# Feed-forward weights in four loads, attention sums in separate rounds, and new step orders in a fused cross-attention and feed-forward kernel

## The diff under test

Four parts. The load of the feed-forward weights (8 rows of 128 x 1024 in float16) becomes four loads of two rows each with a semaphore each, issued at four places of GpSimd's list. The two rounds r of `attend` become steps of their own, so that other products can stand between them. The last group's second round writes to another pair of PSUM banks, and its output is copied in two halves. The orders of the lists of all engines are new; the number of products is unchanged. In the lists below only what the text speaks of is kept.

```diff
+LAST = len(GROUPS) - 1
+FFN_LOADS = 4
 SP_STEPS = (
-    ("load_x", 0), ("load_raw", 0), ("load_raw", 1), ("load_raw", 2), ("load_raw", 3), ("load_x", 1),
+    ("load_x", 0), ("load_raw", 0), ("load_raw", 1), ("load_raw", 2), ("load_x", 1), ("load_raw", 3),
...
-    ("load_raw", 15), ("load_raw", 16), ("load_raw", 17), ("load_raw", 18), ("load_raw", 19), ("load_raw", 20),
-    ("turn_v",), ("load_raw", 21), ("load_bo",), ("load_raw", 22), ("load_raw", 23), ("load_raw", 24),
+    ("load_raw", 15), ("load_raw", 16), ("load_raw", 17), ("load_raw", 18), ("load_bo",), ("load_raw", 19),
+    ("load_raw", 20), ("turn_v",), ("load_raw", 21), ("load_raw", 22), ("load_raw", 23), ("load_raw", 24),
 POOL_STEPS = (
...
-    ("normalise", 9), ("normalise", 10), ("normalise", 11), ("load_ffn",), ("normalise", 12), ("normalise", 13),
-    ("normalise", 14), ("normalise", 15), ("add_bo", 0), ("add_bo", 1), ("inv_std", 2), ("inv_std", 3),)
+    ("normalise", 6), ("normalise", 7), ("split_lo", 19, 0, 2), ("split_lo", 18, 1, 2), ("load_ffn", 0),
+    ("normalise", 8), ("normalise", 9), ("normalise", 10), ("normalise", 11), ("split_lo", 22, 1, 2),
+    ("normalise", 12), ("normalise", 13), ("normalise", 14), ("normalise", 15), ("add_bo", 0), ("add_bo", 1),
+    ("load_ffn", 1), ("inv_std", 2), ("load_ffn", 2), ("load_ffn", 3), ("inv_std", 3),)
 ACT_STEPS = (
...
-    ("split_hi", 5), ("split_hi", 6), ("split_hi", 7), ("split_hi", 9), ("split_hi", 8), ("xt_out", 1),
-    ("k_out", 0), ("split_hi", 10), ("split_hi", 11), ("k_out", 1), ("split_hi", 12), ("split_hi", 13),
+    ("xt_out", 0), ("split_hi", 6), ("split_hi", 7), ("split_hi", 9), ("xt_out", 1), ("split_hi", 8),
+    ("split_hi", 10), ("k_out", 0), ("k_out", 1), ("split_hi", 11), ("split_hi", 12), ("split_hi", 13),
 PE_STEPS = (
-    ("transpose_x", 0), ("kv_chunk", 0), ("kv_chunk", 1), ("kv_chunk", 2), ("kv_chunk", 3), ("kv_chunk", 4),
-    ("kv_chunk", 5), ("transpose_x", 1), ("kv_chunk", 6), ("kv_chunk", 7), ("q_steps", 0, 2, 0, 1),
+    ("kv_chunk", 0), ("transpose_x", 0), ("kv_chunk", 1), ("kv_chunk", 2), ("kv_chunk", 3), ("kv_chunk", 4),
+    ("transpose_x", 1), ("kv_chunk", 5), ("kv_chunk", 6), ("kv_chunk", 7), ("q_steps", 0, 3, 0, 1),
...
-    ("q_steps", 1, 3, 0, 1), ("q_steps", 1, 2, 5, 6), ("q_steps", 1, 3, 1, 3), ("attend", 0),
-    ("q_steps", 1, 2, 6, 7), ("q_steps", 1, 3, 3, 4), ("q_steps", 1, 2, 7, 8), ("q_steps", 1, 3, 4, 8),
+    ("attend", 0, 0), ("q_steps", 1, 3, 4, 5), ("q_steps", 1, 2, 3, 4), ("attend", 0, 1),
+    ("q_steps", 1, 2, 4, 6), ("q_steps", 1, 3, 5, 6), ("q_steps", 1, 2, 6, 8), ("q_steps", 1, 3, 6, 8),
...
-            def load_ffn():
+            def load_ffn(i):
                 pool.wait_ge(q_done, J * G)
-                pool.dma_start(ffn_s[:, :, :], ffn_w.rearrange("(k p) n -> p k n", p=P)).then_inc(ffn_loaded, 16)
+                k0, k1 = 2 * i, 2 * i + 2
+                pool.dma_start(ffn_s[:, k0:k1, :], ffn_w[k0 * P:k1 * P, :].rearrange("(k p) n -> p k n", p=P)).then_inc(
+                    ffn_loaded[i], 16)
...
-            def attend(grp):
+            def attend(grp, r):
...
-                for r in range(2):
-                    if r == 1:
-                        pe.wait_ge(pv_half, grp + 1)
+                elif grp < LAST:
+                    pe.wait_ge(pv_half, grp + 1)
+                pair = bank_pair[1] if grp == LAST and r else bank_pair[3]
...
             def transpose_x2(b):
                 pe.wait_ge(xn2_ready, b + 1)
-                if b == 0:
-                    pe.wait_ge(exp_done, N_UNIT)
-                else:
-                    pe.wait_ge(y_ready, len(GROUPS))
+                pe.wait_ge(y_ready, LAST + 2)
...
-                    if s == 0:
-                        pe.wait_ge(ffn_loaded, 16)
+                    if b == 0 and s < KC and s % 2 == 0:
+                        pe.wait_ge(ffn_loaded[s // 2], 16)
```

More of the change, by code:

```diff
@@ L78 @@
     ("store", 0, 0), ("store", 0, 1), ("store", 1, 0), ("store", 1, 1), ("store", 1, 2),)
 POOL_STEPS = (
[L82 to L85, removed]
@@ L86 @@
-    ("normalise", 6), ("normalise", 7), ("split_lo", 18, 0, 2), ("split_lo", 19, 1, 2), ("normalise", 8),
-    ("normalise", 9), ("normalise", 10), ("normalise", 11), ("load_ffn",), ("normalise", 12), ("normalise", 13),
-    ("normalise", 14), ("normalise", 15), ("add_bo", 0), ("add_bo", 1), ("inv_std", 2), ("inv_std", 3),)
+    ("inv_std", 0), ("split_lo", 1, 0, 1), ("split_lo", 2, 0, 1), ("inv_std", 1), ("split_lo", 8, 0, 1),
+    ("scale_consts",), ("split_lo", 15, 1, 2), ("split_lo", 16, 0, 2), ("normalise", 0), ("normalise", 1),
@@ new lines @@
+    ("normalise", 2), ("normalise", 3), ("split_lo", 20, 0, 2), ("normalise", 4), ("normalise", 5),
+    ("normalise", 6), ("normalise", 7), ("split_lo", 19, 0, 2), ("split_lo", 18, 1, 2), ("load_ffn", 0),
+    ("normalise", 8), ("normalise", 9), ("normalise", 10), ("normalise", 11), ("split_lo", 22, 1, 2),
+    ("normalise", 12), ("normalise", 13), ("normalise", 14), ("normalise", 15), ("add_bo", 0), ("add_bo", 1),
+    ("load_ffn", 1), ("inv_std", 2), ("load_ffn", 2), ("load_ffn", 3), ("inv_std", 3),)
@@ L91 @@
 ACT_STEPS = (
-    ("split_hi", 0), ("split_hi", 1), ("split_hi", 2), ("split_hi", 3), ("xt_out", 0), ("split_hi", 4),
-    ("split_hi", 5), ("split_hi", 6), ("split_hi", 7), ("split_hi", 9), ("split_hi", 8), ("xt_out", 1),
-    ("k_out", 0), ("split_hi", 10), ("split_hi", 11), ("k_out", 1), ("split_hi", 12), ("split_hi", 13),
+    ("split_hi", 1), ("split_hi", 0), ("split_hi", 2), ("split_hi", 3), ("split_hi", 4), ("split_hi", 5),
+    ("xt_out", 0), ("split_hi", 6), ("split_hi", 7), ("split_hi", 9), ("xt_out", 1), ("split_hi", 8),
@@ L99 @@
-    ("exps", 11), ("y_out", 1), ("split_hi", 21), ("split_hi", 23), ("exps", 12), ("exps", 13), ("y_out", 2),
-    ("split_hi", 22), ("exps", 14), ("split_hi", 24), ("exps", 15), ("y_out", 3), ("x2t_out", 0),
+    ("q_out", 0, 3), ("split_hi", 17), ("exps", 0), ("exps", 1), ("exps", 2), ("exps", 3), ("q_out", 1, 0),
+    ("q_out", 1, 1), ("split_hi", 20), ("split_hi", 19), ("exps", 4), ("exps", 5), ("exps", 6), ("exps", 7),
+    ("y_out", 0), ("q_out", 1, 2), ("q_out", 1, 3), ("split_hi", 18), ("exps", 8), ("exps", 9), ("exps", 10),
@@ L101 @@
+    ("exps", 11), ("y_out", 1), ("split_hi", 22), ("split_hi", 21), ("exps", 12), ("split_hi", 23),
+    ("exps", 13), ("split_hi", 24), ("y_out", 2), ("exps", 14), ("exps", 15), ("y_out", 3), ("x2t_out", 0),
     ("x2t_out", 1),)
 DVE_STEPS = (
-    ("x_stats", 0), ("x_norm", 0), ("split_lo", 0, 0, 1), ("split_lo", 1, 0, 1), ("split_lo", 2, 0, 1),
-    ("x_stats", 1), ("split_lo", 4, 0, 1), ("split_lo", 5, 0, 1), ("x_norm", 1), ("split_lo", 6, 0, 1),
-    ("xt_out", 0), ("split_lo", 7, 0, 1), ("split_lo", 9, 0, 1), ("xt_out", 1), ("split_lo", 8, 1, 2),
@@ L108 @@
[L108 to L117, removed]
@@ L118 @@
-    ("recip", 13), ("split_lo", 21, 0, 2), ("y_out", 2), ("row_max", 15), ("split_lo", 22, 1, 2),
-    ("split_lo", 22, 0, 2), ("split_lo", 24, 0, 2), ("recip", 14), ("turn_p", 12), ("recip", 15),
-    ("split_lo", 23, 1, 2), ("turn_p", 13), ("turn_p", 14), ("turn_p", 15), ("split_lo", 24, 1, 2),
+    ("x_stats", 0), ("split_lo", 0, 0, 1), ("x_norm", 0), ("x_stats", 1), ("split_lo", 3, 0, 1),
+    ("split_lo", 4, 0, 1), ("x_norm", 1), ("split_lo", 5, 0, 1), ("xt_out", 0), ("split_lo", 6, 0, 1),
@@ new lines @@
+    ("split_lo", 7, 0, 1), ("split_lo", 9, 0, 1), ("xt_out", 1), ("split_lo", 10, 0, 1), ("split_lo", 11, 0, 1),
+    ("split_lo", 12, 1, 2), ("split_lo", 13, 0, 2), ("split_lo", 12, 0, 2), ("split_lo", 14, 0, 2),
+    ("split_lo", 13, 1, 2), ("split_lo", 14, 1, 2), ("split_lo", 15, 0, 2), ("v_out", 0), ("v_out", 1),
+    ("row_max", 0), ("split_lo", 17, 1, 2), ("row_max", 1), ("split_lo", 16, 1, 2), ("recip", 0),
+    ("row_max", 2), ("recip", 1), ("row_max", 3), ("recip", 2), ("turn_p", 0), ("turn_p", 1), ("recip", 3),
@@ new lines @@
+    ("split_lo", 17, 0, 2), ("turn_p", 2), ("row_max", 4), ("turn_p", 3), ("row_max", 5),
+    ("split_lo", 20, 1, 2), ("recip", 4), ("row_max", 6), ("row_max", 7), ("recip", 5), ("split_lo", 19, 1, 2),
+    ("recip", 6), ("turn_p", 4), ("turn_p", 5), ("recip", 7), ("turn_p", 6), ("y_out", 0), ("turn_p", 7),
+    ("row_max", 8), ("row_max", 9), ("row_max", 10), ("recip", 8), ("split_lo", 18, 0, 2), ("recip", 9),
+    ("row_max", 11), ("turn_p", 8), ("recip", 10), ("turn_p", 9), ("recip", 11), ("turn_p", 10), ("y_out", 1),
@@ L121 @@
+    ("row_max", 12), ("turn_p", 11), ("split_lo", 21, 1, 2), ("row_max", 13), ("row_max", 14),
+    ("split_lo", 23, 1, 2), ("recip", 12), ("split_lo", 21, 0, 2), ("recip", 13), ("turn_p", 12), ("y_out", 2),
+    ("row_max", 15), ("split_lo", 23, 0, 2), ("recip", 14), ("split_lo", 22, 0, 2), ("turn_p", 13),
+    ("recip", 15), ("split_lo", 24, 0, 2), ("turn_p", 14), ("turn_p", 15), ("split_lo", 24, 1, 2),
     ("x2_out", 0, 0), ("y_out", 3), ("x2_out", 0, 1), ("x2_stats", 0), ("x2_norm", 0), ("x2t_out", 0),
@@ L126 @@
 PE_STEPS = (
```

(129 more changed lines are left out.)

3 lines of the change are left out of this document (removed).

## The program it belongs to

```python
x = x + xattn(_layernorm(x), ctx, ctx, Wq, bq, Wk, bk, Wv, bv, Wo, bo)
x = x + ffn(_layernorm(x), kernel, scale)

def xattn(query, key, value, Wq, bq, Wk, bk, Wv, bv, Wo, bo):
    # EMBED 1024, 32 query heads and 8 key/value heads of 32
    Q = query @ Wq + bq
    K = key @ Wk + bk
    V = value @ Wv + bv
    scores = jnp.einsum('bhgqd,bhkd->bhgqk', Q, K) * scale
    w = jax.nn.softmax(scores, axis=-1)
    y = jnp.einsum('bhgqk,bhkd->bhgqd', w, V)
    return y.transpose(0, 3, 1, 2, 4).reshape(B, S, EMBED) @ Wo + bo

def ffn(x, kernel, scale):
    x_ei = jnp.concatenate([x[..., :819], -4.0 * x[..., 819:]], axis=-1)
    return scale * jnp.einsum('bsi,if->bsf', x_ei, kernel)
```

## Baseline

| what | us |
|---|---|
| three runs, median (lowest to highest) | 109.0 (108.29 to 110.12) |
| profiled execution, its own time | 109.0 |
| its span, slowest core (core 4) | 106.8 |
| spans of the 8 cores, 0 to 7 | 103.4, 102.6, 105.3, 104.8, 106.8, 102.9, 103.2, 105.0 |
| mean granted TensorE clock of cores 2, 4 and 7; of core 6; of the others | 0.984; 0.998; 1.000 |
| busy on core 4: PE, DVE, ACT, POOL | 99.1, 68.6, 57.1, 44.9 |

### Its profile

How to read it: one execution, slowest core, us unless ns; L and a number is a source line. 1 busy time by engine, 2 the same in 40 slices (tenths; PEclk the granted TensorE clock), 3 DMA queues, 4 the chain that set the end, 5 groups by cost and what they waited for, 6 DMA issues and landing times.

```text
span 106.8 us, 2877 instructions; the slowest of 8 cores (102.6 to 106.8 us)
## 1 busy us (share of the span) xinstructions
PE 99.1 (93%) x1184; PEld 83.0 (78%) x1184; DVE 68.6 (64%) x123; ACT 57.1 (53%) x176; POOL 44.9 (42%) x44
## 2 busy tenths in 40 slices
PE   4999979999999999993799999999999999999990
PEld 4999859899999999891697787688877885464470
DVE  0177558978942773687633878987997738847221
ACT  4033656499818999999516999899202012012000
POOL 2020620070790598798870388080998110200000
PEclk9999999999999999999959999999999999999999
DMA  1999999998896399998314000894000000020222
GB/s 41 239 272 309 302 268 369 342 336 325 262 301 219 54 265 318 216 192 325 132 18 184 0 6 0 248 403 143 0 0 6 0 0 6 0 98 0 98 98 98
DMA packets 6428, 17.35 MB, mean 162 GB/s; under 512 B 656, under 2 KB 1168, under 8 KB 6416
## 3 DMA queue, kind: packets, MB, share of 16 engines
q1 hardware_dynamic: 5376, 15.08, 46.2%
q0 software_dynamic: 1040, 2.10, 6.4%
HBM read 14.29 MB, written 1.05 MB: 144 GB/s over the span
## 4 chain that ended last, share of the span: by engine, by line
PE 77%; DMA 12%; SPq 4%; issue 3%; DVE 1%; ACT 1%
PE bank L737 23%; PE bank L806 21%; PE bank L839 13%; DMA kvx_raw<-kvx 12%; PE bank L783 9%; PE bank L756 4%; SPq L331 3%; PE bank L676 2%; PE bank L682 2%; PE bank L822 2%; DVE kvx_s L525 1%; PE bank L717 1%; ACT kvx_s L453 1%; SPq L323 1%; DVE x L633 0%
## 5 line engine op out<-in xcount | busy, mean ns | idle before, releaser
L737 PE MATMUL bank<-xt,wq_s 128*128 128x256 f32 x192 | 25.4, 295 | 0.0
L737 PEld LDWEIGHTS bank<-xt,wq_s 128*128 128x128 f32 x192 | 24.6, 202 | 0.4 <-issue 0.2
L408 POOL TENSOR_TENSOR pr<-pr,rsum 128x512 f32<-128x512 f32 x16 | 18.1, 1135 | 13.4 <-DVE rsum L578 13.3
L481 ACT ACTIVATE pr<-bank,nb 128x128 f32<-128x128 f32 x64 | 22.8, 437 | 1.5 <-DVE nb L571 1.5
L481 ACT ACTIVATION_READ_ACCUMULATOR pr<-bank,nb 128x1 f32 x64 | 17.3, 277 | 0.0
L806 PE MATMUL bank<-wo_a,qy 128*128 128x512 f32 x60 | 15.4, 400 | 0.0
L839 PE MATMUL bank<-ffn_s,xnt 128*128 128x512 f16 (+2 forms) x80 | 14.2, 337 | 0.0
L806 PEld LDWEIGHTS bank<-wo_a,qy 128*128 128x128 f32 x60 | 10.9, 188 | 2.9 <-issue 0.6
L571 DVE TENSOR_REDUCE nb<-bank 128x4 f32<-128x512 f32 x16 | 10.3, 672 | 4.0 <-PE bank L756 4.0
L453 ACT ACTIVATE kvx_s<-kvx_raw 128x768 fp32r<-128x768 f32 (+2 forms) x9 | 7.0, 775 | 10.8 <-DMA kvx_raw<-kvx 10.8
L839 PEld LDWEIGHTS bank<-ffn_s,xnt 128*128 128x128 f16 x80 | 7.2, 98 | 6.7 <-issue 0.5
(11 more groups left out here) (50 smaller groups left out, 139.1 us busy)
## 6 DMA issues: line engine op xcount, KB each, us to landing
raw<-wq SPq DMA_DIRECT2D x8, 512.0 KB, 15.2
raw<-wo SPq DMA_DIRECT2D x8, 512.0 KB, 6.9
kvx_raw<-kvx SPq DMA_DIRECT2D x7, 384.0 KB, 11.2
ffn_s<-ffn_w POOLq DMA_DIRECT2D x1, 2048.0 KB, 8.4
x<-x SPq DMA_DIRECT2D x2, 512.0 KB, 6.7
out<-x SPq DMA_DIRECT2D x3, 256.0 KB, 2.0
bo_s<-bo SPq DMA_DIRECT2D x1, 512.0 KB, 10.2
v_turned<-v_s SPq DMA_DIRECT2D x2, 192.0 KB, 5.3
```

The source lines that it names most:

```text
L408: pool.tensor_tensor(pr[n % PR][:, :, :], pr[n % PR][:, :, :], rsum[n % 2][:, :].unsqueeze(2).broadcast_to([P, G, P]), ALU.mult).then_inc( ...
L481: last = act.activation(pr[n % PR][:, g, :], score[n % U4][:, g * P:(g + 1) * P], ACT.Exp, bias=nb[n % U4][:, g:g + 1], accum_out=sums[n % ...
L737: last = pe.matmul(q_bank[j][g][:, 0:TOK], wq_s[j][:, k // 2, w_part, k % 2, g * P:(g + 1) * P], xt[:, k, x_part, :], start=k == 0 and (w_ ...
```

## Expected

TensorE was taken as busy almost without a gap from 24 us, so gains could come only at the load-paced start and where a core stalls: 109.0 - 1.2 - 0.4 = 107.4 us, range 105.0 to 109.8 us.

## Measured

New time over old: 1.050, so slower.

The kernel after takes 114.15 us (median of 12 runs, 113.18 to 121.34) against 110.05 us for the kernel before in the same comparison (12 runs, 107.7 to 111.66). The ratio is 1.050, with a 95% interval of 1.042 to 1.058. It, like every ratio given here with an interval, is taken over the runs in which neither die of the chip ran slow against the other, while the medians are of all runs and give 114.15 / 110.05 = 1.037. The change makes the kernel 4 to 5% slower. In the profiled execution of 113.18 us the slowest core, core 6, has a span of 111.0 us. Before, the slowest span was 106.8 us.

What follows compares the result with a forecast made beforehand.

Steps and rivals of the forecast that it cites:

- a lesser risk: SyncE's queue: the earlier load of bo (10.2 us) ahead of V's turned copies might slow the kernel; no cost was put on it.
- The start: First Wq pair: transposing x a chunk earlier, copying it before that pair and running K/V first should take off about 1.2 us.
- The rounds of the sums as own steps: Rounds of the sums: other products placed between them hide small drains, put at 0.4 us in all.
- The stall without a visible wait: First `attend`, core 4: 2.22 us stall, then 1.45 us at lower clock; counted as nothing, up to 3.7 us if gone everywhere.
- The late weight loads: Last two loads, issued around the second layer norm: at 8.4 us each, TensorE waits some 3 us in `ffn`, about 112 us.

## Review

### Why the prediction was wrong

The forecast was 107.4 us, 1.6 us faster than before; measured were 114.15 us, 4.1 us slower than before in the same comparison. Before itself, on which the sum was built with 109.0 us, took 110.05 us there; that 1.05 us is part of the distance, and not of the error in direction.

**The main cause: the load of bo, moved ahead of V's turned copies.** The prediction named this move, but as a lesser risk without a price, and its sum held nothing for it. This is the step that failed. In SyncE's list the 512 KB load of bo waits for the first Q products (35.77 us), and two Wo loads and the six small copies of V stand behind it. On the slowest core the last copy landed at 49.85 us, 9.26 us after its issue, where the kernel before had copies landing in 4.2 to 7.3 us on its eight cores. TensorE's first `attend` waited 2.7 us for it, and its granted clock then lay at 0.54, 0.50 and 0.68 in three stretches of 4 us, so that 21 products took 4.78 us instead of 2.70 us. With this one load moved early in the kernel before, the time rose from 109.12 to 112.29 us, and seven of eight cores waited. With it moved back in the kernel after, the time fell from 114.15 to 110.46 us, and no core waited. With the load left early and only the split of the first Wq pair cut in two again, the time stayed at 114.57 us. Bo itself is read only by `add_bo`, which GpSimd began at 80.38 us in the kernel after, so nothing was gained by having it early. The Trainium skill, "DMA: Bandwidth & Descriptors", section "Queues, rings and completion order", says that each DMA engine consumes the descriptors of a queue in ring order; the landing times of the copies agree with that, as their median was 6.9 to 8.4 us with bo in front and 2.3 to 3.1 us with bo moved back. They do not prove it alone: with bo back and only SyncE's wait for the Q products kept where the early load had it, the median was 4.4 to 6.3 us, so the wait has a part in it.

The price could have been bounded from before. The turned copies landed at up to 45.65 us on core 4, by issue and longest landing, and `attend` began at 47.57 us: a slack of 1.9 us. Core 3 had less: its last copy was issued at 40.84 us, the longest landing was 7.3 us, and its `attend` began at 48.22 us, a slack of 0.1 us. In 24 to 48 us the row of core 4 in the kernel before was

```profile
24.00:48.00 24.00, 24.00 (x274) 23.33 (x277) 15.62 (x28) 20.37 (x62) 15.72 (x13) 1.00 0.85 240
```

At these 240 GB/s (the last column) 512 KB take 2.2 us, an estimate from this row, and that is more than the slack. What followed was larger than that excess, because the wait took the clock with it: of the 6.28 us between core 6 and core 5 after, 4.44 us are products at the lower clock.

**The start: 1.2 us were to be gained, and 0.5 us were lost.** The prediction read a chain over the copies of the transposed x on core 5 and took nearly its whole length as gain. In the kernel before only cores 1, 3 and 5 waited for those copies (0.6 to 1.7 us); the slowest core, core 4, did not, so those copies were not on its path. The block of 96 early Q products ended at 35.5 us before and at 36.0 us after, in the mean of the cores. The wait for x went away as foreseen, but two things stood right behind it. On four cores PE waited 0.2 to 1.2 us for GpSimd's uncut split of the first Wq pair (2.4 us, where before two engines had a half each). Whether the uncut split cost time is not shown: the block ended at 36.9 us with bo back and the split uncut, and at 36.1 us with bo back and the split cut, but also at 36.0 us in the kernel after with the split uncut. On the others the K and V products were simply still running: core 6 after has no gap of note from 19.3 us to the first Q product at 23.67 us. TensorE was at its own work there, and a chain of some cores had been taken for the limit of all.

**The rounds of the sums as own steps: 0.4 us were to be gained, and none was.** The drains between the rounds did shrink: two rounds took 1.12 + 0.04 + 1.15 = 2.31 us before and 1.08 + 1.08 = 2.16 us after. But the products put between them are cut into more stretches. On core 5, which kept its clock in both kernels, the 96 products of the output projection took 22.92 us in six stretches before and 23.57 us in nine after. From the first of them to the last VectorE operation it is 46.96 us before and 47.17 us after, and the other cores lie within 0.1 us of these. So the new order of steps costs 0.2 us there: 0.45 us less in three groups of rounds, 0.65 us more in the products. The sum counted the gain and not its price.

**The stall without a visible wait: nothing was counted for it, and that was not the miss.** In the kernel before, TensorE stood still for 2.22 us in the first `attend` on core 4, and its next 21 products took 1.45 us more at a lower clock. (The "up to 3.7 us" put on it looked at core 4 alone: without the stall core 3 would have been the slowest, at 104.8 - 1.07 = 103.7 us of span, 3.1 us less.) In the kernel after, no core shows it next to the wait for the copies. With bo back alone it showed on five cores, and in the two kernels that have bo late and the split cut in two it was 0.5 us or less. Those two kernels took 106.93 and 106.69 us, about the time that was forecast for the change, but by luck and by another way than the terms of the sum: their undisturbed cores are not faster than before, but fewer cores stall. The waits of the profile do not name what the stall waits for, but the packets of its instruction queue (q8) point to it; their times stand in the packet records of the trace (core 4 before; packets, MB, share):

```profile
q8 instruction: 9, 0.15, 0.6%
```

Each of the nine carries 16 KB. The third came at 49.08 to 50.13 us on core 4, and the stalled product, the 74th of the first `attend`, started at 51.38 us. In all 15 such stalls of all traces that product started 1.2 to 1.6 us after this packet had ended, and on no core of any trace did it start sooner than 1.18 us after it. With bo back alone the packet began 10.5 to 12.6 us after the first block of Q products had ended, before 10.9 to 13.4 us. With bo back and SyncE's wait for the Q products added it began 6.6 to 10.5 us after, and no core stalled. So the stall fits a wait for instructions that are loaded late beside the other transfers; no run changed that load alone, so this is read from the times and not shown by an experiment. With bo back the kernel took 107.52 us with the added wait and 110.46 us without; with the split cut in two as well the same pair differed by only 0.24 us, so what the wait is worth stays open.

**The late weight loads: the feared case did not come.** The strongest way to slower was put at 112 us, from loads of 8.4 us each. They took 3.6 to 5.7 us, where a quarter of the one load's time had been put at 2.1 us, and TensorE waited for none of them. That the kernel became slower, as in that scenario, came from the other risk, the load of bo.

### What to carry to other kernels

When a load is moved forward in a queue, price it by what it is moved ahead of: take each transfer behind it, its landing time in the trace, and the moment at which its reader wants it, and compare the slack with the bytes that are put in front. A load whose reader comes 40 us later has no business ahead of small copies whose reader comes in 10 us. A TensorE that is busy without gaps can turn a short wait into a longer loss through its clock (here 2.7 us of wait, then 4.44 us of slower products), and with eight cores the slowest one sets the time, so count how many cores meet the event and not only how long it is on one. A gap of some 0.04 us between two steps is not worth filling if the filling cuts a long block of products in pieces: weigh the whole path on a core that nothing disturbs.

### What the runs showed of the hardware

- A wait of 2.7 us cost more afterwards than by itself: on core 6 after, granted clocks of 0.54, 0.50 and 0.68 followed in the next three stretches of 4 us, though TensorE was busy for 4.00 us in each. Shorter waits went either way. A wait of 0.9 us (core 5 after) and stalls of up to 0.7 us with bo back cost no clock, nor did a wait of 1.3 us (core 5 with bo early and the split cut in two). A wait of 0.8 us did (core 4 of the kernel before with bo early: granted clock 0.57 in 50 to 54 us, and 4.13 us for the 21 products). Before, core 3 kept a clock of 1.000 with a stall of 1.07 us, and core 2 fell to 0.984 with 1.10 us.
- The six copies of V, 64 to 192 KB each, took between 2.0 and 10.3 us to land: 2.0 to 3.8 us with bo back alone, 4.2 to 7.3 us in the kernel before, 6.6 to 9.5 us in the kernel after. Their size hardly mattered: in the kernel after the medians on core 6 were 8.5 us for 192 KB, 7.3 us for 128 KB and 7.6 us for 64 KB.

```profile
v_turned<-v_s SPq DMA_DIRECT2D x2, 192.0 KB, 8.5
...
v_turned<-v_s SPq DMA_DIRECT2D x2, 128.0 KB, 7.3
...
v_turned<-v_s SPq DMA_DIRECT2D x2, 64.0 KB, 7.6
```
- The 74th product of the first `attend` never started sooner than 1.18 us after the end of the third 16 KB packet of the instruction queue, on 64 cores of 8 traces; where the packet ended late, TensorE stood still for up to 2.22 us, with nothing in the profile's waits to name it.
